# Mask, sign and row maximum of both attentions in one VectorE pass, and the normalisation ahead of the inverse root on GpSimd

## The chip, the cores and the metric

The kernel runs on the eight cores of one Trainium2 chip. Each core computes two of the sixteen sequences with no exchange between cores; the weights are read by all. The metric is the device time of the slowest core in microseconds. Three runs of the kernel before gave 354.00, 353.48 and 355.92, median 354.0.

## The reference

```python
def _forward(x, ...):                        # b, s, d = x.shape: 16, 256, 128; H, HD = 16, 64
    xn = _rmsnorm(x, gamma1)
    q, k = _rope(q, theta), _rope(k, theta)  # from xn @ q_w + q_b, xn @ k_w + k_b
    scores = jnp.einsum('bhqd,bhkd->bhqk', q, k) * scale
    causal = jnp.tril(jnp.ones((s, s), dtype=bool))
    scores = jnp.where(causal, scores, -jnp.inf)
    attn = jax.nn.softmax(scores, axis=-1)
    ctx = jnp.einsum('bhqk,bhkd->bhqd', attn, v)
    attn_out = ctx @ o_w + o_b + xn
    an = _rmsnorm(attn_out, gamma2)
    # router softmax over 31 experts, top 3 as gates; every expert computed densely
    return shared + routed + an + attn_out

x = x + 0.5 * _L0_ffn_ref(_layernorm(x), ...)   # FFN0: attention and experts
x = x + _L0_attn_ref(_layernorm(x), ...)        # RET: retention, 8 heads with decay
x = x + 0.5 * _L0_ffn_ref(_layernorm(x), ...)   # FFN1: as FFN0, same weights
```

The change touches the causal softmax of the two `_forward` calls, 16 heads of 64 each.

## The kernel before

A core holds 512 tokens: two sequences of 256. The program has three layers, FFN0, RET and FFN1, on five in-order engine queues written by hand, joined by counting semaphores (class `Signal`). In a feed-forward layer the attention comes first, in 16 units (`UNITS`); a unit is one pair of heads of one sequence. Units 0 to 7 are the first sequence. Then come the router and 32 experts for each sequence.

The scores of a unit lie in two PSUM banks, one for each head, and the two pairs of banks `S[u % 2]` alternate. Of the causal matrix three blocks of 128 x 128 are kept: columns 0 to 127 are query tile 0 on key tile 0, columns 128 to 255 query tile 1 on key tile 0, columns 256 to 383 query tile 1 on key tile 1. The first and the third lie on the diagonal and need the mask. A query tile q of a head h has its own maximum, so a unit has four: two over 128 columns and two over 256.

What a step `u` of `attention` issues, in the order of each engine's queue:

- PE (L1089 on): masks of unit u (L1037, identity times a table of 0 and -1e30, in bf16, starting the accumulation group); from u = 4 on the transposes of unit u - 3 (L1060) and the context matmuls of unit u - 4 (L1073, L1074); scores of unit u (L1046); the query and key projection of unit u + 3 (`pair`, L985). At u = 12 comes the output projection of the first sequence, at u = 13 the projection of unit 15, at u = 14 and 15 parts of the second sequence's output.
- DVE (L1547 on): reciprocal of the row sums of unit u - 1 (L1550), which waits for ACT's exponentials; negated maxima of unit u (L1555, L1556), which wait for PE's scores; rotation of unit u + 3 (L1531, four instructions of 256 columns). In FFN0 alone, in 12 of the 16 units, one piece of the expert weights is split into its low part (L1434). At u = 14 follow the mean square of the first sequence's attention output (L1584) and its normalisation (L1589).
- ACT (L805 on): copy of the transposed probabilities (L759), copy of the context (L769), in FFN0 the high part of a weight piece (L734), then the four exponentials of unit u with row sums (L775).
- POOL (L622 on): normalisation of the probabilities of unit u - 1 (L631, four instructions), last step of the rotation of unit u + 2 (L585), which also waits for a transfer that swaps neighbouring rows; in FFN0 every fourth weight piece (L568). At u = 14 the inverse root `rsqrt` (L577) of the mean square stands first, ahead of the normalisation of unit 13; the rotation of unit 15 stands behind both.

PE's masks of unit u wait until the exponentials of unit u - 2 have left the bank. Unit 15's projection is late by one step, because it takes the place of the output projection at u = 12, and its rotation on POOL is in step 14.

## Time and profile before

| | |
|---|---|
| runs, us | 354.00, 353.48, 355.92 |
| profiled execution, us | 354.88 |
| its span, slowest core (core 2), us | 353.1 |
| spans of the eight cores, us | 349.1 to 353.1 |
| mean granted clock of the cores | 0.981 to 0.995 |
| busy share PE, DVE, ACT, POOL | 92%, 79%, 72%, 50% |
| chain of waits by engine | PE 50%, DVE 22%, POOL 10% |
| attention of FFN0, us from the span's start | about 19 to 94 |
| attention of FFN1 | about 223 to 289 |

The span is the time between the first and the last instruction; the run's own time is 1.8 us longer. A busy share is an average over stages that have different limits, so the stages are read one by one. Start-to-start distance of two instructions of one engine is what an instruction costs a full engine; its record is longer, since the ends overlap the next one. The granted clock is that of TensorE alone, 1.00 for 2.4 GHz and 0.50 for 1.2 GHz.

### The profile page before, as it was taken

The numbers are of one execution on the slowest core, as the hardware profiler recorded it, in microseconds if no ns is written. First come the engines' busy times: TensorE is split into PE (matmuls) and PEld (weight loads), VectorE is DVE, ScalarE is ACT, GpSimd is POOL, SyncE is SP. The second block draws the span as 40 slices with busy tenths as digits, with TensorE's granted clock in tenths as the row PEclk, the third lists the DMA queues.
The fourth block names the chain that finished last, engine by engine and source line by source line (L and its number), as shares of the span: only waits on it lengthen the run. The fifth ranks groups of instructions, "written<-read, shape, count | busy, mean of one in ns | idle before, by whom it ended". The sixth has DMA issues, their size and how long they took to land.

```text
span 353.1 us, 7784 instructions; the slowest of 8 cores (349.1 to 353.1 us)
## 1 busy us (share of the span) xinstructions
PE 323.9 (92%) x2656; PEld 283.6 (80%) x2656; DVE 277.2 (79%) x785; ACT 255.3 (72%) x718; POOL 177.9 (50%) x276
## 2 busy tenths in 40 slices
PE   7759999997998899989998889899999799999996
PEld 7547788875888798977887788678888678899995
DVE  3899999663497999898699658987874338799895
ACT  3768999774877797763666667787876486788893
POOL 2246899984374342132147663698894527211100
PEclk9998999996999999999999999999999899999999
DMA  6851532420830000000000000222120000000000
GB/s 125 215 190 51 160 122 89 121 92 2 265 145 2 0 4 0 2 1 3 0 0 3 3 0 30 77 76 89 61 92 24 9 0 2 0 4 3 15 2 16
DMA packets 13240, 18.46 MB, mean 52 GB/s; under 512 B 2320, under 2 KB 7312, under 8 KB 13072
## 3 DMA queue, kind: packets, MB, share of 16 engines
q1 hardware_dynamic: 11248, 15.41, 13.6%
q10 hardware_dynamic: 1952, 2.56, 2.7%
q8 instruction: 21, 0.34, 0.4%
q14 instruction: 19, 0.16, 0.2%
HBM read 10.62 MB, written 0.26 MB: 31 GB/s over the span
## 4 chain that ended last, share of the span: by engine, by line
PE 50%; DVE 22%; POOL 10%; issue 7%; ACT 6%; DMA 3%; SPq 1%; ACTq 0%; DVEq 0%; POOLq 0%
PE bank L985 7%; PE scores L985 6%; POOL G L631 5%; DVE gated L1673 5%; PE scores L1046 5%; PE bank L1201 4%; PE bank L1016 4%; DVE V L1669 4%; PE transposes L985 4%; PE transposes L1060 4%; PE scores L1192 3%; PE bank L1073 3%; POOL E L585 3%; PE transposes L1201 3%; DMA G<-in_wv 2%
## 5 line engine op out<-in xcount | busy, mean ns | idle before, releaser
L631 POOL TENSOR_SCALAR G<-G,rinv 128x128 f32<-128x128 f32 (+1 forms) x128 | 55.8, 453 | 17.4 <-DVE rinv L1550 17.4
L1673 DVE TENSOR_TENSOR gated<-V,gated 128x256 fp32r<-128x256 f32 x128 | 61.3, 484 | 0.0
L775 ACT ACTIVATE G<-scores,negm 128x128 f32<-128x128 f32 (+1 forms) x128 | 52.1, 423 | 12.0 <-DVE negm L1556 11.8
L1669 DVE TENSOR_TENSOR V<-V,scores 128x256 f32<-128x256 f32 x124 | 51.0, 413 | 3.0 <-PE scores L1192 1.2
L654 POOL TENSOR_SCALAR gated<-V 128x256 fp32r<-128x256 f32 x30 | 14.9, 498 | 74.3 <-DVE V L1669 71.2
L868 ACT ACTIVATE gated<-V 128x256 fp32r<-128x256 f32 x98 | 40.4, 413 | 15.5 <-DVE V L1669 15.1
L853 ACT ACTIVATE V<-scores,c_cols 128x256 f32<-128x256 f32 x86 | 39.8, 470 | 7.6 <-PE scores L985 5.9
L1192 PE MATMUL scores<-gates,sel 128*128 128x256 f32 x124 | 37.9, 309 | 6.6 <-DVE V L1669 6.4
L1046 PE MATMUL scores<-E 64*128 64x128 f32 x384 | 31.2, 297 | 7.9 <-POOL E L585 5.4
L585 POOL TENSOR_TENSOR E<-E 128x512 f32<-128x512 f32 x27 | 34.4, 1275 | 4.7 <-DMA E<-E 4.4
L1046 PEld LDWEIGHTS scores<-E 64*128 64x128 f32 x384 | 24.9, 193 | 14.1 <-POOL E L585 6.7
L1201 PE MATMUL transposes<-gated,hi_rew 128*128 128x256 f32 x124 | 32.6, 285 | 0.0
L1192 PEld LDWEIGHTS scores<-gates,sel 128*128 128x128 f32 x124 | 23.1, 188 | 11.6 <-DVE V L1669 10.5
L1201 PE MATMUL bank<-gated,hi_rew 128*128 128x256 f32 x124 | 31.6, 288 | 0.1
L759 ACT ACTIVATE PT<-transposes 128x768 f32<-128x768 f32 x32 | 26.2, 819 | 6.1 <-PE transposes L1060 6.1
L1060 PE MATMUL transposes<-c_identf,G 128*128 128x128 f32 x192 | 27.8, 283 | 0.2 <-POOL G L631 0.2
L775 ACT ACTIVATION_READ_ACCUMULATOR G<-scores,negm 128x1 f32 x128 | 26.7, 208 | 0.0
L1555 DVE TENSOR_REDUCE negm<-scores 128x2 f32<-128x256 f32 x32 | 13.3, 415 | 17.0 <-PE scores L1046 16.7
L1531 DVE SCALAR_TENSOR_TENSOR E<-bank,qbh,CS 128x256 f32<-128x256 f32 x50 | 23.9, 478 | 1.5 <-PE bank L985 1.4
L1060 PEld LDWEIGHTS transposes<-c_identf,G 128*128 128x128 f32 x192 | 22.8, 146 | 1.3 <-POOL G L631 0.5
L985 PE MATMUL scores<-actH,hi_rew 128*128 128x256 f32 x84 | 23.9, 284 | 0.0
L1201 PEld LDWEIGHTS bank<-gated,hi_rew 128*128 128x128 f32 x124 | 23.0, 189 | 0.9 <-DVE gated L1673 0.5
(315 smaller groups left out, 1008.6 us busy)
## 6 DMA issues: line engine op xcount, KB each, us to landing
E<-E SPq DMA_DIRECT2D x54, 128.0 KB, 2.0
C<-in_rew SPq DMA_DIRECT2D x4, 256.0 KB, 7.1
C<-in_rew ACTq DMA_DIRECT2D x4, 256.0 KB, 3.0
c_decay<-in_decay SPq DMA_DIRECT2D x1, 1024.0 KB, 8.7
E<-in_rew ACTq DMA_DIRECT2D x3, 256.0 KB, 2.7
G<-in_wv SPq DMA_DIRECT2D x2, 256.0 KB, 7.1
c_ow<-in_ow SPq DMA_DIRECT2D x1, 512.0 KB, 8.3
N<-in_rew ACTq DMA_DIRECT2D x2, 256.0 KB, 2.9
```

The costliest lines, as they stand in the source:

```text
L585: pool.tensor_tensor(dst, dst, swapped, ALU.subtract).then_inc(qk_rot.sem, 1)
L631: last = pool.tensor_scalar(w, w, rinv[:, n % NPB, q, h:h + 1], 1.0, ALU.mult, ALU.mult)
L775: last = act.activation(prob[:, u % NPB, h, a:b], S[u % 2][:, h, a:b], ACT.Exp, bias=negm[:, u % 2, q, h:h + 1], accum_out=rsum[:, u % NPB ...
L853: act.activation(hsb[e % NH], h_ps(e), ACT.Gelu, bias=col("shb1") if k == 0 else col("reb1", k - 1)).then_inc(h_out.sem, 1)
L868: act.activation(gated_hi(e), hsb[e % NH], ACT.Copy).then_inc(hi_out_act.sem, 1)
L985: last = pe.matmul(dst, w if tok is None else y, y if tok is None else w, start=k == 0, stop=k == 2)
L1046: last = pe.matmul(S[u % 2][:, h, at:at + P], qk[r, 0, q_at:q_at + P], qk[r, 1, k_at:k_at + P], start=False, stop=at == 2 * P)
L1060: last = pe.transpose(pt_ps[h][:, q * P:(q + 1) * P], w[:, q * P:(q + 1) * P], W["identf"][:, :])
L1192: pe.matmul(gate_ps(e), sel[:, k - 1:k].broadcast_to((PARTS * SLOT, P)), gT[:, batch[g]], start=True, stop=True).then_inc(gb_acc.sem, 1)
L1201: last = pe.matmul(y_ps[g], weights[n][:, at:at + P], h, start=(k, j) == (0, 0), stop=(k, j) == (EXPERTS, 2))
L1669: dve.tensor_tensor(hsb[e % NH], hsb[e % NH], gate_ps(e), ALU.mult).then_inc(hg_out.sem, 1)
L1673: dve.tensor_tensor(gated_lo(e), hsb[e % NH], gated_hi(e).bitcast(F32), ALU.subtract)\
```

## The change

The mask matmuls and their identity in bf16 go. Each score matmul now starts and ends its own accumulation group. A table `masks` of 256 columns holds 128 columns of zeros and then the causal mask. For each head and query tile one fused instruction adds the table to the block, multiplies by -1, writes the result back to the same place in PSUM, and keeps the running minimum, which is the negated row maximum; the block of query tile 0 takes the table's second half, that of query tile 1 (256 columns) the whole. ACT takes exp(-s' + negm) with scale -1. PE's wait for a free bank moves from ahead of the transposes to ahead of the scores. On POOL the inverse root of step 14 goes behind the normalisation of unit 13.

```diff
--- before.py
+++ after.py
@@ -84,7 +84,8 @@
     "identf": (P, P), "g1row": (P, P), "g2row": (P, P), "obrow": (P, P),
     "cols": (P, 99), "rbrow": (P, SLOT),
 }
-IN_BF16 = {"identb": (P, P), "maskneg": (P, P)}
+IN_BF16 = {"masks": (P, 2 * P)}
+FAR = 3.0e38
 PARTS = 4
 
 
@@ -619,8 +620,6 @@
 
             def attention(layer):
                 for u in range(UNITS + 1):
-                    if u == LAST_PAIR + 1:
-                        rsqrt(layer, 1, 0)
                     if u >= 1:
 
                         n = u - 1
@@ -630,6 +629,8 @@
                                 w = prob[:, n % NPB, h, a:b]
                                 last = pool.tensor_scalar(w, w, rinv[:, n % NPB, q, h:h + 1], 1.0, ALU.mult, ALU.mult)
                         last.then_inc(p_norm.sem, 1)
+                    if u == LAST_PAIR + 1:
+                        rsqrt(layer, 1, 0)
                     for n in (([1, 2] if layer == FFN0 else [2]) if u == 0 else []):
                         rotated(layer, n)
                     for n in made_beside(u - 1):
@@ -707,10 +708,9 @@
 
 
             rsqrt(FFN0, 0, 0)
-            pool.wait_ge(s_identf, 16)
-            pool.tensor_copy(W["identb"][:, :], W["identf"][:, :]).then_inc(s_ready, 1)
+            pool.memset(W["masks"][:, 0:P], 0.0).then_inc(s_ready, 1)
             pool.wait_ge(s_mask, 16)
-            pool.tensor_copy(W["maskneg"][:, :], mask_in).then_inc(s_ready, 1)
+            pool.tensor_copy(W["masks"][:, P:2 * P], mask_in).then_inc(s_ready, 1)
             rsqrt(FFN0, 0, 1)
             rotated(FFN0, 0)
             pool.wait_ge(s_small, 16 * len(small_consts))
@@ -773,7 +773,7 @@
                 for h in range(2):
                     for q, (a, b) in enumerate(((0, P), (P, SC))):
                         last = act.activation(prob[:, u % NPB, h, a:b], S[u % 2][:, h, a:b], ACT.Exp,
-                                              bias=negm[:, u % 2, q, h:h + 1], accum_out=rsum[:, u % NPB, q, h:h + 1])
+                                              bias=negm[:, u % 2, q, h:h + 1], scale=-1.0, accum_out=rsum[:, u % NPB, q, h:h + 1])
                 last.then_inc(p_exp.sem, 1)
 
             def fetch_exp():
@@ -1019,23 +1019,16 @@
                     last.then_inc(o_acc.sem, 1)
 
 
-            def masks(layer, u):
+            def bank_free(layer, u):
                 if u >= 2:
                     pe.wait_ge(p_exp.sem, p_exp.at(layer, u - 1))
                 else:
-                    if layer == FFN0:
-                        pe.wait_ge(s_ready, 2)
                     if layer == FFN0:
                         pe.wait_ge(s_sin, 3)
                     else:
                         pe.wait_ge(v_out.sem, v_out.at(layer, 2 + u))
                     if layer == FFN1 and u == 1:
                         pe.wait_ge(x_new.sem, x_new.at(RET, CB))
-
-                for h in range(2):
-                    diagonal = S[u % 2][:, h, :].rearrange("p (a s) -> p a s", a=2)[:, :, 0:P]
-                    pe.matmul(diagonal, W["identb"][:, :], W["maskneg"][:, :].unsqueeze(1).broadcast_to((P, 2, P)),
-                              start=True, stop=False)
 
             def scores(layer, u):
                 pe.wait_ge(qk_rot.sem, qk_rot.at(layer, u + 1))
@@ -1044,7 +1037,7 @@
                     for h in range(2):
                         r = slice(HD * h, HD * (h + 1))
                         last = pe.matmul(S[u % 2][:, h, at:at + P], qk[r, 0, q_at:q_at + P], qk[r, 1, k_at:k_at + P],
-                                         start=False, stop=at == 2 * P)
+                                         start=True, stop=True)
                 last.then_inc(s_acc.sem, 1)
 
             def turned(layer, n):
@@ -1088,14 +1081,13 @@
 
             def attention(layer):
                 for u in range(UNITS + LAG):
-                    if u < UNITS:
-                        masks(layer, u)
                     if u > LAG:
                         turned(layer, u - LAG)
                         if u == LAG + 1:
                             pe.wait_ge(v_out.sem, v_out.at(layer, 2 * TT))
                         context(layer, u - LAG - 1)
                     if u < UNITS:
+                        bank_free(layer, u)
                         scores(layer, u)
                     if u == LAG:
                         turned(layer, 0)
@@ -1552,9 +1544,15 @@
                         attended(layer, 0)
                     if u < UNITS:
                         dve.wait_ge(s_acc.sem, s_acc.at(layer, u + 1))
-                        dve.tensor_reduce(negm[:, u % 2, 0, :], S[u % 2][:, :, 0:P], AX_X, ALU.max, negate=True)
-                        dve.tensor_reduce(negm[:, u % 2, 1, :], S[u % 2][:, :, P:SC], AX_X, ALU.max, negate=True)\
-                            .then_inc(mx.sem, 1)
+                        if (layer, u) == (FFN0, 0):
+                            dve.wait_ge(s_ready, 2)
+                        for h in range(2):
+                            for q, (a, b) in enumerate(((0, P), (P, SC))):
+                                block = S[u % 2][:, h, a:b]
+                                last = dve.tensor_tensor_reduce(out=block, in0=block, in1=W["masks"][:, P - q * P:2 * P], scale=-1.0,
+                                                                scalar=FAR, op0=ALU.add, op1=ALU.min,
+                                                                accum_out=negm[:, u % 2, q, h:h + 1])
+                        last.then_inc(mx.sem, 1)
                     for n in ([1, 2] if (layer, u) == (FFN0, 0) else []) + made_beside(u):
                         if n == QKS:
                             low_part(layer, 0, 1, col("g1"))
```

On DVE, in step 7 of FFN0's attention (`negm` the negated maxima, `rinv` the reciprocal of the row sums, `s_acc` the scores of a unit, `p_exp` its exponentials), before:

```order
L1550 RECIPROCAL rinv<-rsum 128x4 [waits p_exp]
L1555 TENSOR_REDUCE negm<-scores 128x2 [waits s_acc]
L1556 TENSOR_REDUCE negm<-scores 128x2
L1531 SCALAR_TENSOR_TENSOR E<-bank,qbh,CS 128x256 [waits qk_acc,s_swapped0]
L1531 SCALAR_TENSOR_TENSOR E<-bank,c_cols,CS 128x256
L1531 SCALAR_TENSOR_TENSOR E<-bank,qbh,CS 128x256
L1531 SCALAR_TENSOR_TENSOR E<-bank,c_cols,CS 128x256
L1434 SCALAR_TENSOR_TENSOR lo_rew<-C,hi_rew 128x512 [waits s_hi]
L1550 RECIPROCAL rinv<-rsum 128x4 [waits p_exp]
```

and now:

```order
L1542 RECIPROCAL rinv<-rsum 128x4 [waits p_exp]
L1552 ISA scores,negm<-scores,c_masks 128x128 [waits s_acc]
L1552 ISA negm 128x1
L1552 ISA scores,negm<-scores,c_masks 128x256
L1552 ISA negm 128x1
L1552 ISA scores,negm<-scores,c_masks 128x128
L1552 ISA negm 128x1
L1552 ISA scores,negm<-scores,c_masks 128x256
L1552 ISA negm 128x1
L1523 SCALAR_TENSOR_TENSOR E<-bank,qbh,CS 128x256 [waits qk_acc,s_swapped0]
```

Two reductions have become four fused instructions and four reads of the accumulator, each of them a row of type ISA; the rotation stands behind all eight. DVE has 865 rows for 673, 192 more: 6 for each of 32 units.

On PE, from one projection to the next in FFN0, step 5 (`transposes<-G` the transposed probabilities, `bank<-PT,V` the context), before:

```order
L985 MATMUL bank<-actL,hi_wk 128x256
L1037 MATMUL scores<-c_maskneg,c_identb 128x2x128 [waits p_exp]
L1037 MATMUL scores<-c_maskneg,c_identb 128x2x128
L1060 MATMUL transposes<-c_identf,G 128x128 [waits pt_out,p_norm]
L1060 MATMUL transposes<-c_identf,G 128x128 x5
L1073 MATMUL bank<-PT,V 64x256 [waits c_out,pt_out]
L1074 MATMUL bank<-PT,V 64x128
L1073 MATMUL bank<-PT,V 64x256
L1074 MATMUL bank<-PT,V 64x128
L1046 MATMUL scores<-E 128x128 [waits qk_rot]
L1046 MATMUL scores<-E 128x128 x5
```

and now:

```order
L985 MATMUL bank<-actL,hi_wk 128x256
L1053 MATMUL transposes<-c_identf,G 128x128 [waits pt_out,p_norm]
L1053 MATMUL transposes<-c_identf,G 128x128 x5
L1066 MATMUL bank<-PT,V 64x256 [waits c_out,pt_out]
L1067 MATMUL bank<-PT,V 64x128
L1066 MATMUL bank<-PT,V 64x256
L1067 MATMUL bank<-PT,V 64x128
L1039 MATMUL scores<-E 128x128 [waits qk_rot,p_exp]
L1039 MATMUL scores<-E 128x128 x5
```

The two masks are gone, and the wait for `p_exp` has moved from them to the first score matmul.

On POOL, in FFN0's steps 13 and 14 (`p_inv` the reciprocal, `n_var` the mean square), before:

```order
L631 TENSOR_SCALAR G<-G,rinv 128x128
L631 TENSOR_SCALAR G<-G,rinv 128x256
L577 TENSOR_TENSOR rs<-wv,half_neg 128x2 [waits n_var]
L631 TENSOR_SCALAR G<-G,rinv 128x128 [waits p_inv]
L631 TENSOR_SCALAR G<-G,rinv 128x256
L631 TENSOR_SCALAR G<-G,rinv 128x128
L631 TENSOR_SCALAR G<-G,rinv 128x256
L585 TENSOR_TENSOR E<-E 128x512 [waits s_swapped1,qk_cos]
```

and now:

```order
L630 TENSOR_SCALAR G<-G,rinv 128x128
L630 TENSOR_SCALAR G<-G,rinv 128x256
L630 TENSOR_SCALAR G<-G,rinv 128x128 [waits p_inv]
L630 TENSOR_SCALAR G<-G,rinv 128x256
L630 TENSOR_SCALAR G<-G,rinv 128x128
L630 TENSOR_SCALAR G<-G,rinv 128x256
L578 TENSOR_TENSOR rs<-wv,half_neg 128x2 [waits n_var]
L586 TENSOR_TENSOR E<-E 128x512 [waits s_swapped1,qk_cos]
```

The root `rs` has moved behind the four instructions of normalisation 13, and stays ahead of unit 15's rotation.

## Rows read from the trace of the kernel before

**Rows 1.** Page, part 4, shares of the span by engine
```profile
PE 50%; DVE 22%; POOL 10%; issue 7%; ACT 6%; DMA 3%; SPq 1%; ACTq 0%; DVEq 0%; POOLq 0%
```

**Rows 2.** Windows, core 2: window, length, busy us (instructions) of each engine, clock
```profile
19.10:44.65 25.55, 22.50 (x185) 18.05 (x185) 24.70 (x59) 20.48 (x72) 17.07 (x27) 0.93 0.38 127
44.93:66.19 21.26, 21.05 (x205) 16.91 (x206) 20.09 (x47) 20.40 (x69) 21.26 (x32) 1.00 0.34 110
66.19:76.07 9.88, 9.88 (x95) 8.62 (x96) 5.11 (x13) 5.83 (x21) 9.88 (x17) 1.00 0.28 83
222.70:235.69 12.99, 12.95 (x109) 10.10 (x110) 11.24 (x31) 11.29 (x40) 10.47 (x18) 1.00 0.25 93
235.69:263.47 27.78, 27.78 (x273) 22.61 (x274) 22.44 (x56) 21.98 (x81) 24.65 (x43) 1.00 0.21 78
```

**Rows 3.** Timeline, second attention, PE: start us, length us, engine, line, operation
```profile
246.81 0.39 PE L1037 MATMUL scores<-c_maskneg,c_identb 128*128 128x256 bf16 x2
...
247.04 0.82 PE L1060 MATMUL transposes<-c_identf,G 128*128 128x128 f32 x6
...
250.28 0.39 PE L1037 MATMUL scores<-c_maskneg,c_identb 128*128 128x256 bf16 x2
```

**Rows 4.** Timeline, second attention, DVE, same step
```profile
246.11 0.42 DVE L1555 TENSOR_REDUCE negm<-scores 128x2 f32<-128x256 f32 x1 [0.49 <-PE scores L1046]
246.45 0.68 DVE L1556 TENSOR_REDUCE negm<-scores 128x2 f32<-128x512 f32 x1
247.07 0.48 DVE L1531 SCALAR_TENSOR_TENSOR E<-bank,qbh,CS 128x256 f32<-128x256 f32 x1
...
248.91 0.18 DVE L1550 RECIPROCAL rinv<-rsum 128x4 f32<-128x4 f32 x1 [0.18 <-ACT G L775]
```

**Rows 5.** Timeline, second attention, ACT, same step
```profile
247.16 0.37 ACT L775 ACTIVATE G<-scores,negm 128x128 f32<-128x128 f32 x1 [0.69 <-DVE negm L1556]
247.43 0.19 ACT L775 ACTIVATION_READ_ACCUMULATOR G<-scores,negm 128x1 f32 x1
247.52 0.47 ACT L775 ACTIVATE G<-scores,negm 128x256 f32<-128x256 f32 x1
```

**Rows 6.** Timeline, routing, DVE, small instructions
```profile
92.41 0.09 DVE L1630 MATCH_VALUE_LOAD rest<-E,aff 128x8 f32 x1
92.49 0.18 DVE L1630 MATCH_REPLACE8 rest<-E,aff 128x40 f32<-128x40 f32 x1
```

**Rows 7.** Timeline, end of both attentions, POOL
```profile
78.56 2.13 POOL L631 TENSOR_SCALAR G<-G,rinv 128x128 f32<-128x128 f32 x4
...
274.49 0.71 POOL L577 TENSOR_TENSOR rs<-wv,half_neg 128x2 f32<-128x2 f32 x1 [6.08 <-DVE wv L1584]
...
275.19 1.62 POOL L631 TENSOR_SCALAR G<-G,rinv 128x128 f32<-128x128 f32 x4
...
276.78 1.26 POOL L585 TENSOR_TENSOR E<-E 128x512 f32<-128x512 f32 x1
```

**Rows 8.** Timeline, end of both attentions, DVE pass 14 and PE scores 15
```profile
76.07 0.39 DVE L1555 TENSOR_REDUCE negm<-scores 128x2 f32<-128x256 f32 x1
...
81.98 1.65 PE L1046 MATMUL scores<-E 64*128 64x128 f32 x12 [3.27 <-POOL E L585]
...
273.26 0.42 DVE L1555 TENSOR_REDUCE negm<-scores 128x2 f32<-128x256 f32 x1 [0.49 <-PE scores L1046]
...
278.09 1.25 PE L1046 MATMUL scores<-E 64*128 64x128 f32 x12 [2.11 <-POOL E L585]
```

**Rows 9.** Timeline, end of the second attention, PE of core 0
```profile
277.33 0.94 PE L1046 MATMUL scores<-E 64*128 64x128 f32 x12 [2.12 <-POOL E L585]
...
282.75 0.66 PE L1073 MATMUL bank<-PT,V 128*64 128x256 f32 x4 [0.21 <-ACT C L769]
```

**Rows 10.** Timeline, end of the second attention, PE of core 2
```profile
285.12 0.66 PE L1073 MATMUL bank<-PT,V 128*64 128x256 f32 x4 [0.21 <-ACT C L769]
```

**Rows 11.** Timeline, end of the second attention, ACT of core 2
```profile
282.90 0.36 ACT L775 ACTIVATE G<-scores,negm 128x128 f32<-128x128 f32 x1
```

## The prediction

> **What bounds the kernel now.** I read the page's chain of waits first, to see which engine owns the end [rows 1]: PE 50%, DVE 22%, POOL 10%. Then the busy time by stretch over both attentions [rows 2], because only those are touched. In the second feed-forward layer's attention PE is busy in all 27.78 us between pass 4 and pass 12 ("pass" is here the negated row maximum of one unit, its number the unit's), eight steps at 3.47 us; DVE is busy 22.44 of them. In the first layer's attention DVE also splits weights, and is busy 24.70 of 25.55 us and 20.09 of 21.26 us. So the same added DVE work finds room in one layer and almost none in the other.
>
> Then one step of the second layer on each engine. PE [rows 3]: the mask matmuls start at 246.81, the transposes behind them at 247.04, and the next masks at 250.28: 0.23 us of each 3.47 us step is masks. DVE [rows 4]: the two reductions start at 246.11 and 246.45, the rotation at 247.07: 0.96 us for the pass. ACT [rows 5] begins the exponentials at 247.16, after the whole pass. DVE's reciprocal at 248.91 waits for ACT, and the next pass stands behind it. That gives a loop besides PE's: 246.11 to 248.91 and about 0.10 more for the reciprocal, 2.90 us, 0.57 us under PE's step.
>
> Last, the place where unit 15 is waited for. In the second layer POOL waits for the variance and starts its inverse root at 274.49; behind it stand normalisation 13 (1.62 us) and the rotation of unit 15 (1.26 us), and only then can unit 15's scores run. In the first layer normalisation 13 starts at 78.56 and takes 2.13 [rows 7]. PE sits idle 3.27 and 2.11 us there [rows 8].
>
> **The parts and their price.**
>
> *Masks off PE.* 2 x 32 matmuls go, 0.23 us a step where PE sets the pace, nothing elsewhere. PE's step becomes 3.47 - 0.23 = 3.24 us.
>
> *The pass.* Two reductions become four fused instructions over the same 768 columns, each with an accumulator read behind it: 8 instructions for 2. No row shows either kind on DVE. From [rows 4] 256 columns take 0.34 us start to start and 512 take 0.62, so 0.28 per 256 columns and 0.06 per instruction; four fused ones are 2 x (0.20 + 0.34) = 1.08 us. For the read I take 0.09: ACT's own accumulator read holds its engine from 247.43 to 247.52 [rows 5], and DVE's small 8-column instruction takes 0.08 [rows 6]. The pass is then 1.08 + 4 x 0.09 = 1.44 us, **0.48 more than now**. Lower end: reads free, 1.08, +0.12. Upper end: nothing overlaps, each fused instruction costs the whole record of a rotation instruction, 0.48 for 256 columns [rows 4] and 0.14 less for 128, and each read the 0.18 of a small record [rows 6]: 2 x 0.82 + 4 x 0.18 = 2.36, +1.40. I take the low middle because ACT's accumulating form costs it only the read's own 0.09.
>
> The Trainium skill ("VectorE: DVE Perf Modes", the section on the TRN2 errata) gives an op with a PSUM source 120 cycles on top of its columns, 0.39 us for 256 of them. In [rows 4] it is 0.34. By that page of the Trainium skill, with 0.06 a read, the pass would be 1.54 us as an estimate and the sum some 3 us later. The Trainium skill's "Vector Engine (DVE) Microarchitecture Reference", section 5.2, has about 75 ns of fixed cost also for programs of the fused kind; no row here shows one.
>
> *First layer, added DVE time.* Passes 0 to 5: six times 0.48 = 2.9 us against 0.85 us of idle DVE in the 25.55 us: +2.0. Passes 6 to 11: 20.09 + 2.9 = 23.0 us of DVE work in what was 21.26: +1.7. From pass 12 to 14, 9.88 us: PE is bound by the first output projection, masks off gives -0.23, pass 13 gives +0.48: +0.25. POOL was busy in all of the 21.26 and 9.88 us, but on a backlog that a slower DVE only thins.
>
> *Second layer.* Passes 0 to 3: 11.24 + 4 x 0.48 = 13.2 us against 12.99: +0.2. Then eight steps: the loop is 2.90 + 0.48 = 3.38 us, DVE's own work 3.1, PE's 3.24, so 3.38 for 3.47: -0.75. **Of the 0.23 us that PE gains in a step, DVE and ACT hand back 0.14.** Pass 12 to 14: -0.23 where the projection binds PE, -0.09 in the other step: -0.3.
>
> *POOL's swap.* Normalisation 13 needs only the reciprocal that stands before pass 14, so it now runs during that pass, where POOL waited. Second layer: the root starts 274.49 - 273.26 = 1.23 us behind the start of pass 14; plus 0.48 it is 1.71, plus 0.70 for the root, 1.26 for the rotation and 0.05 to PE: 3.72, where 4.83 stands now (273.26 to 278.09): -1.1. First layer: I keep the longer 2.13 us of its normalisation 13, counted from the reciprocal ahead of pass 14, so the root starts at 2.2 us, and scores 15 at 2.2 + 0.70 + 1.26 + 0.05 = 4.2 us, against 5.91 (76.07 to 81.98): -1.7. What is queued behind the later root is the normalised activations; they are transposed only after scores 15, and 0.4 us late they are still in time. Pass 15 itself is hidden: scores 15 start at 278.09, take 1.25 us and the pass 0.96, so it is done by 280.3, and ACT, held by other work, takes it up at 282.90 [rows 11]. The bank check of PE moves behind the transposes, later than the exponentials it checks: nothing. Start-up: DVE now waits for the mask table instead of PE, but comes to it at 19.1 us, behind weight work: nothing.
>
> Sum so far: first layer 2.0 + 1.7 + 0.25 - 1.7 = +2.25; second 0.2 - 0.75 - 0.3 - 1.1 = -1.95. **Together +0.3 us.**
>
> *The clock.* Behind the 2.11 us of idle PE in the second layer, core 2 falls to half clock and needs 7.03 us from scores 15 to a context matmul (278.09 to 285.12) [rows 10]; core 0, idle 2.12 us, keeps full clock and needs 5.42 [rows 9]. That is 1.6 us. With scores 15 earlier by 1.1 and 1.7 us the two gaps shrink to about 1.2 and 1.6 us. A fall is then less likely, not excluded; bounds 0 and -3.2, and I count one of the two: -1.6.
>
> Total -1.3 us. The profiled execution took 354.9 us (span 353.1), 0.9 above the median of 354.0. So 353.6 against its own, and **352.7 us** against the median.
>
> **Rivals.**
>
> *Slower: the read waits for its pass.* An instruction's record is longer than its spacing: 0.42 against 0.34 for 256 columns [rows 4]. If the accumulator can only be read when the pass has written its end, each fused instruction costs 0.08 more: 1.08 + 4 x 0.08 + 4 x 0.09 = 1.76 us, 0.80 more than now in place of 0.48. Both layers become bound by DVE and its loop with ACT, and 27 of the 32 passes lie on the path: 27 x 0.32 = +8.6, about **361 us**. It decides from a pass of 1.62 us on (4.8 us over my sum), and I am even with the kernel before at 1.49. For it: the read wants a value that the last column of its pass decides. Against it: ACT's pair shows no such wait. Chance 0.27. The Trainium skill's rule that the next op cannot issue until the pipe is empty ("VectorE: DVE Perf Modes", section on the DRAIN) is this rival; for plain ops the rows, with a start before the record's end, speak against it.
>
> *Slower by much: output and input share a PSUM bank.* The fused form writes its block back in place, and no row of DVE does that. At half rate 768 columns cost 0.8 us more in each pass: 27 x 0.8 = 21 us, **374 us**. Chance 0.04.
>
> *Faster.* Reads hide behind the next pass (about 0.04 each, 0.28 in place of 0.48: some 20 passes still count, -4) or the clock holds in both layers (another -1.6): **348.5 us**. Chance 0.20.
>
> *Nothing moves:* what POOL gives in the tails is taken by the waits behind it (the squares on ACT, the transfer for unit 15): +2.8 on my sum, 355.5. Chance 0.09, inside the range.
>
> **How the numbers follow.** The forecast itself has 0.40 (pass 1.36 to 1.52 us, one clock fall more or less: 350 to 355). About 1% (3.5 us) is what a measurement of this kernel can tell from no change. Faster by over 1%, under 350.5: the fast rival and the edge of the forecast, 0.24. Slower, over 357.5: the waiting read, the bank, and some edge, 0.32. Within: 0.44. The range leaves out most of the half-rate case and the far ends: 348.5 to 362.
>
> **What would show it.** Right: passes of 1.4 to 1.5 us start to start, with reads spaced 0.09; steps of 3.4 us in the second layer with PE idle a little in each, 3.7 to 3.9 in the first; scores 15 some 3.7 and 4.2 us behind pass 14; no wait of POOL for the variance ahead of normalisation 13. Wrong: passes over 1.6 us, DVE over 90% busy in both attentions, or a second layer still at 3.47 us with PE never idle. The time is most sensitive to the pass: 0.1 us of it is 2.7 us.

## The result, and the profile after

The changed kernel took 350.8 us (median of 8 runs, 350.2 to 352.2) beside 354.5 for the kernel before: ratio 0.9896, 95% interval 0.9866 to 0.9926, 3.7 us less. Its profiled execution took 351.25, span 349.5 (core 4). The forecast was 352.7 with a range of 348.5 to 362.0; the measured time lies in it, 1.9 us under the forecast and at the edge between "within 1%" and "faster". As a change, -1.3 us was forecast and -3.7 measured.

The chain of waits now (page, part 4) answers to [rows 1]; POOL has fallen from 10% to 3%, DVE has risen from 22% to 28%:

```profile
PE 53%; DVE 28%; ACT 7%; issue 5%; POOL 3%; DMA 2%; SPq 1%; DVEq 0%; ACTq 0%; POOLq 0%
```

Windows of core 4, cut at the same instructions as [rows 2] (columns as there; the first row ends, as there, at the reciprocal ahead of pass 6, the others at passes):

```profile
18.67:47.02 28.35, 23.15 (x183) 18.63 (x184) 27.62 (x94) 21.87 (x74) 18.61 (x29) 0.94 0.37 115
47.11:70.68 23.57, 20.76 (x184) 15.75 (x183) 22.88 (x84) 19.65 (x67) 21.32 (x34) 0.93 0.29 102
70.68:80.27 9.59, 9.59 (x93) 8.40 (x94) 5.46 (x25) 5.81 (x21) 6.46 (x12) 1.00 0.21 65
222.79:236.46 13.67, 13.40 (x101) 10.79 (x102) 12.38 (x54) 10.77 (x39) 10.04 (x16) 0.88 0.23 84
236.46:262.63 26.17, 26.17 (x257) 21.25 (x258) 23.96 (x104) 22.16 (x81) 23.79 (x42) 1.00 0.22 80
```

Twelve steps of the first attention became 2.8 and 2.3 us longer, with DVE at 27.62 of 28.35 and 22.88 of 23.57; eight steps of the second became 1.61 shorter; in the fourth row the granted clock is 0.88. POOL, busy in all of 9.88 us of the third row before, is now busy in 6.46 of 9.59.

The pass, DVE, second attention of core 4, answering to [rows 4]:

```profile
239.62 0.18 DVE L1542 RECIPROCAL rinv<-rsum 128x4 f32<-128x4 f32 x1 [0.28 <-ACT G L775]
239.72 0.29 DVE L1552 CUSTOM_DVE_ANT_0 scores<-scores,c_masks 128x128 f32<-128x128 f32 x1
239.92 0.14 DVE L1552 DVE_READ_ACCUMULATOR2_ANT negm<- 128x1 f32 x1
239.92 0.47 DVE L1552 CUSTOM_DVE_ANT_0 scores<-scores,c_masks 128x256 f32<-128x256 f32 x1
240.30 0.14 DVE L1552 DVE_READ_ACCUMULATOR2_ANT negm<- 128x1 f32 x1
240.30 0.33 DVE L1552 CUSTOM_DVE_ANT_0 scores<-scores,c_masks 128x128 f32<-128x128 f32 x1
240.55 0.14 DVE L1552 DVE_READ_ACCUMULATOR2_ANT negm<- 128x1 f32 x1
240.55 0.47 DVE L1552 CUSTOM_DVE_ANT_0 scores<-scores,c_masks 128x256 f32<-128x256 f32 x1
240.94 0.14 DVE L1552 DVE_READ_ACCUMULATOR2_ANT negm<- 128x1 f32 x1
240.94 0.48 DVE L1523 SCALAR_TENSOR_TENSOR E<-bank,qbh,CS 128x256 f32<-128x256 f32 x1
241.33 0.47 DVE L1523 SCALAR_TENSOR_TENSOR E<-bank,c_cols,CS 128x256 f32<-128x256 f32 x1
...
242.87 0.18 DVE L1542 RECIPROCAL rinv<-rsum 128x4 f32<-128x4 f32 x1 [0.28 <-ACT G L775]
```

Each read starts at the same moment as the next fused instruction, and the rotation starts with the last read: **a read adds no time of its own.** A price hidden in the spacing of the fused instruction can't be told apart, but there is little room for one: a fused instruction of 256 columns with its read takes 0.38 us start to start, a rotation instruction of 256 columns, which has no read, 0.39. The pass is 240.94 - 239.72 = 1.22 us, 0.26 more than before (1.20 to 1.23 in all passes of all cores). The page counts 977 DVE instructions, 785 before. Reciprocals stand 3.25 us apart here and alternate between 3.24 and 3.30.

The tails, POOL and then PE of core 4, answering to [rows 7, 8]; pass 14 starts at 80.27 and 271.99:

```profile
80.44 1.66 POOL L630 TENSOR_SCALAR G<-G,rinv 128x128 f32<-128x128 f32 x4 [3.31 <-DVE rinv L1542]
82.07 0.70 POOL L578 TENSOR_TENSOR rs<-wv,half_neg 128x2 f32<-128x2 f32 x1
82.75 1.26 POOL L586 TENSOR_TENSOR E<-E 128x512 f32<-128x512 f32 x1
```

```profile
84.15 0.94 PE L1039 MATMUL scores<-E 64*128 64x128 f32 x12 [1.63 <-POOL E L586]
...
276.00 0.94 PE L1039 MATMUL scores<-E 64*128 64x128 f32 x12 [1.52 <-POOL E L586]
...
281.42 0.66 PE L1066 MATMUL bank<-PT,V 128*64 128x256 f32 x4 [0.22 <-ACT C L769]
```

Scores 15 come 3.88 and 4.01 us behind pass 14 (5.91 and 4.83 before), the idle stretches are 1.63 and 1.52 us, and from scores 15 to the context matmul it is 5.42 us, the full-clock time of [rows 9].

To see where time went on all cores, both kernels and every experiment are cut at the same events. Medians of the eight cores, us: A first pass to the reciprocal of unit 6, B to that of unit 12, C to scores 15, D to the transposes of the gates; then E to the first pass of FFN1, F to the reciprocal of unit 3, G to that of unit 12, H to scores 15, I to the gates. "fell" counts cores whose clock fell in D, I and F, in the one profiled execution of each kernel.

| kernel | A | B | C | D | E | F | G | H | I | fell |
|---|---|---|---|---|---|---|---|---|---|---|
| before | 28.99 | 20.88 | 12.98 | 11.98 | 128.00 | 12.06 | 31.52 | 11.82 | 12.08 | 8, 5, 0 |
| changed | 31.43 | 22.75 | 9.85 | 10.50 | 128.10 | 13.13 | 29.60 | 10.19 | 10.50 | 2, 0, 4 |
| e1 order only | 29.14 | 20.75 | 11.05 | 10.49 | 127.99 | 12.04 | 31.52 | 10.32 | 10.50 | 0, 0, 0 |
| e2 pass only | 31.90 | 22.76 | 11.74 | 11.84 | 128.07 | 13.16 | 29.60 | 11.69 | 11.84 | 8, 7, 4 |
| e3 fused in FFN1 | 28.82 | 20.63 | 11.16 | 10.50 | 127.99 | 13.08 | 29.54 | 10.19 | 10.49 | 2, 0, 4 |
| e4 filler | 28.65 | 20.96 | 12.99 | 10.49 | 128.00 | 12.04 | 31.52 | 11.82 | 10.49 | 0, 0, 2 |
| e5 low parts early | 31.22 | 21.54 | 11.40 | 11.82 | 128.08 | 12.86 | 29.60 | 10.19 | 10.49 | 5, 0, 3 |
| e6 start filler | 31.81 | 22.77 | 9.39 | 10.50 | 128.11 | 12.87 | 30.33 | 10.19 | 10.49 | 0, 0, 0 |
| e7 no masks | 28.84 | 20.73 | 10.95 | 10.49 | 127.99 | 12.29 | 29.42 | 10.10 | 10.49 | 0, 0, 3 |
| e8 combined | 29.92 | 21.55 | 11.54 | 10.49 | 128.01 | 12.85 | 29.48 | 10.19 | 10.49 | 1, 0, 0 |
| e9 fused from unit 4 | 28.59 | 21.06 | 11.05 | 10.49 | 128.00 | 12.04 | 30.23 | 10.20 | 10.49 | 0, 0, 0 |
| e10 order, cut low parts | 28.62 | 20.63 | 10.93 | 10.50 | 127.97 | 12.04 | 31.52 | 10.32 | 10.49 | 0, 0, 0 |
| e11 changed, cut low parts | 29.40 | 21.62 | 9.43 | 10.49 | 127.98 | 13.50 | 29.59 | 10.19 | 10.50 | 0, 0, 5 |
| e12 one operand | 29.56 | 22.16 | 9.68 | 10.50 | 128.09 | 13.67 | 29.66 | 10.19 | 10.49 | 0, 0, 5 |

F, G and H are cut at reciprocals, and the reciprocal of unit 3 stands 0.93 us ahead of pass 4 in the kernel before, but 0.16 us in the changed kernel where the clock held. So 0.77 us of what F seems to lose and G to gain there is only the place of the cut. From pass to pass, medians of the eight cores, before and changed: passes 0 to 4 of the second attention 12.98 and 13.69 (13.01 on the three cores with neither a fall nor a late transfer), 4 to 12 27.78 and 26.17, 12 to 14 9.79 and 9.35, pass 14 to scores 15 4.84 and 4.00.

### The profile page after: what moved, and what is told of

Same layout as the page of the kernel before. It is cut to its first block, busy times and chain, and to the rows that moved or that the text cites. A ratio compares the mean times of both kernels' runs of the same rounds, so it can differ in the third digit from the quotient of the medians.

```text
span 349.5 us, 7878 instructions; the slowest of 8 cores (344.6 to 349.5 us)
## 1 busy us (share of the span) xinstructions
PE 317.2 (91%) x2592; PEld 277.8 (79%) x2592; DVE 288.8 (83%) x977; ACT 255.7 (73%) x718; POOL 175.7 (50%) x276
## 4 chain that ended last, share of the span: by engine, by line
PE 53%; DVE 28%; ACT 7%; issue 5%; POOL 3%; DMA 2%; SPq 1%; DVEq 0%; ACTq 0%; POOLq 0%
PE bank L985 7%; PE scores L985 7%; PE bank L1016 5%; PE scores L1039 4%; PE bank L1193 4%; DVE E L1523 4%; PE transposes L985 4%; PE transposes L1193 4%; PE scores L1184 4%; DVE gated L1671 4%; PE transposes L1053 3%; PE bank L1066 3%; DVE scores L1552 3%; DVE V L1667 3%; ACT G L775 2%
## 5 line engine op out<-in xcount | busy, mean ns | idle before, releaser
L630 POOL TENSOR_SCALAR G<-G,rinv 128x128 f32<-128x128 f32 (+1 forms) x128 | 52.5, 431 | 23.2 <-DVE rinv L1542 23.2
L1552 DVE CUSTOM_DVE_ANT_0 scores<-scores,c_masks 128x128 f32<-128x128 f32 (+1 forms) x128 | 41.5, 385 | 5.1 <-PE scores L1039 5.0
L985 PE MATMUL scores<-actH,lo_rew 128*128 128x256 f32 x84 | 23.7, 282 | 0.0
```

The source lines that it names most:

```text
L630: last = pool.tensor_scalar(w, w, rinv[:, n % NPB, q, h:h + 1], 1.0, ALU.mult, ALU.mult)
L985: last = pe.matmul(dst, w if tok is None else y, y if tok is None else w, start=k == 0, stop=k == 2)
L1552: last = dve.tensor_tensor_reduce(out=block, in0=block, in1=W["masks"][:, P - q * P:2 * P], scale=-1.0, scalar=FAR, op0=ALU.add, op1=ALU.m ...
```

## The experiments

All ratios are to the kernel before, on the same chip.

**e1, the order alone.** The kernel before with the two moved lines of GpSimd:

```diff
-                    if u == LAST_PAIR + 1:
-                        rsqrt(layer, 1, 0)
                     if u >= 1:
                         ...
+                    if u == LAST_PAIR + 1:
+                        rsqrt(layer, 1, 0)
```

> The kernel before with only GpSimd's order changed: the inverse root of step 14 behind the normalisation of unit 13; masks stay on TensorE, the maxima stay two reductions. Theory A (the order brings the gain, the fused pass costs): unit 15's scores come 1.6 us sooner in the second layer (root at 1.23 us behind pass 14, then 0.70, 1.26, 0.05: 3.2 us in place of 4.83) and 1.7 us sooner in the first (4.2 in place of 5.91); the idle TensorE stretches shrink to 0.5 and 1.6 us and the granted clock no longer falls there, worth about 1.5 us in each layer. Sum 1.6 + 1.7 + 1.5 + 1.6 = 6.4 us less: about 348 us, ratio 0.982, faster than the whole change. Theory B (the masks off TensorE bring it): unit 15 waits for something else once the root is out of its way (the squares on ScalarE, the transfer), scores 15 come at most 0.5 us sooner, and the time is 353 to 354, ratio 0.997 or more.

348.3 us, ratio 0.9827 (0.9792 to 0.9862): theory A. C falls by 1.93 and H by 1.50, and no core falls in D or I. **The two moved lines alone beat the whole change.** POOL's and PE's rows of core 4:

```profile
74.43 3.68 POOL L629 TENSOR_SCALAR G<-G,rinv 128x128 f32<-128x128 f32 x8
78.22 0.71 POOL L577 TENSOR_TENSOR rs<-wv,half_neg 128x2 f32<-128x2 f32 x1
78.90 1.26 POOL L585 TENSOR_TENSOR E<-E 128x512 f32<-128x512 f32 x1
```

```profile
80.22 0.94 PE L1046 MATMUL scores<-E 64*128 64x128 f32 x12 [1.19 <-POOL E L585]
```

Here normalisations 12 and 13 run without a gap (x8); in the changed kernel POOL waits 3.31 us between them.

**e2, the pass alone.** The changed kernel with the old order on GpSimd:

```diff
+                    if u == LAST_PAIR + 1:
+                        rsqrt(layer, 1, 0)
                     if u >= 1:
                         ...
-                    if u == LAST_PAIR + 1:
-                        rsqrt(layer, 1, 0)
```

> The changed kernel with GpSimd's old order: the root of step 14 again ahead of the normalisation of unit 13; the fused pass and the masks off TensorE stay. Theory A: first layer's attention 2.2 us longer than before up to scores 15 (DVE is full there, pass 0.27 us longer), the second layer's start 0.6 longer, its steady steps 1.9 shorter, 0.3 longer between the layers; scores 15 at 4.8 to 5.1 and 5.9 to 6.2 us behind pass 14, the clock falls in both tails as before: +1 to +2 us, about 356, ratio 1.003 to 1.006. Theory B: the gain of the change is kept, 350 to 351 us, ratio 0.990.

357.6 us, ratio 1.0074 (1.0050 to 1.0097): theory A, a little slower than it said. The parts multiply: 0.9827 x 1.0074 = 0.990, the changed kernel's ratio. So the order gives about 6 us and the fused pass takes some 2.5 back.

**e3, the fused pass in the second layer alone,** with the new order.

```diff
+def fused(layer, u):
+    return layer == FFN1
...
-                    if u < UNITS:
+                    if u < UNITS and not fused(layer, u):
                         masks(layer, u)
```

> GpSimd's new order in both layers; the fused pass in the second feed-forward layer alone, the first keeps the mask matmuls and the two reductions. One table of 256 columns holds the identity and the mask in the first layer; its first half is set to zero on GpSimd after the first layer's experts. Theory A (DVE is full in the first layer, so every 0.1 us of pass counts there, and has room in the second): first attention 2 us shorter than in the changed kernel, second as there (steps of 3.27 us): 347 to 348.5 us, ratio 0.980 to 0.983, faster than the changed kernel by 2 to 3 us. Rival (the first layer's attention is not lengthened by the pass; the spread of 61.6 to 65.3 us between cores there is transfers): as the changed kernel, ratio 0.988 to 0.991.

348.0 us, ratio 0.9803 (0.9772 to 0.9835): theory A. A and B are close to those of e1 (28.82, 20.63), G is the changed kernel's (29.54). From the first pass of FFN1 to scores 15 it takes 52.5 us on the four cores where the clock held and 53.1 to 53.4 on the four where it fell, against 53.9 in e1: up to 0.9 us of the 1.4 won goes back there.

**e4, the clock alone.** The kernel before with eight more pairs of mask matmuls ahead of scores 15:

```diff
+                    if u == UNITS - 1:
+                        for _ in range(8):
+                            mask_pair(u)
                     if u < UNITS:
                         scores(layer, u)
```

> The kernel before with 8 more pairs of mask matmuls just ahead of the scores of unit 15 in both feed-forward layers (they add the mask again to blocks that have it; 8 x 0.23 = 1.84 us of TensorE work in idle stretches of 3.27 and 2.11 us). Nothing else moves: scores 15 start at the same distance from pass 14, 5.91 and 4.83 us. Theory A (the fall of the granted clock behind these two idle stretches costs 1.5 us each, and is on the path): the clock stays at 1.00 in both, scores 15 to the gates takes 10.5 us on every core in place of 11.8 to 12.7: 3 us less, 351 us, ratio 0.991. Rival (the fall is hidden behind GpSimd, DVE and ScalarE, or the filler work delays the scores): ratio 0.997 to 1.002.

352.3 us, ratio 0.9919 (0.9890 to 0.9947), 2.9 us by the ratio: theory A. C and H stay (12.99, 11.82), D and I are 10.49 on all eight cores. PE of core 2:

```profile
77.37 1.92 PE L1040 MATMUL scores<-c_maskneg,c_identb 128*128 128x256 bf16 x16
80.76 0.94 PE L1049 MATMUL scores<-E 64*128 64x128 f32 x12 [1.47 <-POOL E L585]
```

Scores 15 take 0.94 us at 2.4 GHz where they took 1.65 in [rows 8]. Work that nobody needs made the kernel faster, so **both falls of the clock lay on the path:** one alone is worth 1.5 or 1.6 us in D or I, not 2.9.

**e5, the low weight parts earlier** in the first layer of the changed kernel:

```diff
+                    if 2 <= u < UNITS and layer == FFN0 and STREAM[u - 1] in LOW_DVE:
+                        low_weights(STREAM[u - 1])
                     for n in ... made_beside(u):
                         rotate(layer, n)
```

> The changed kernel with one instruction moved: in the first feed-forward layer, steps 2 to 15, VectorE's low weight part comes between the fused pass and the rotation, no longer behind the rotation. In the trace of the changed kernel this instruction (512 columns, two operands in SBUF) takes 0.68 us where GpSimd runs its normalisation (one operand), and 1.2 to 2.4 us where it meets GpSimd's two-operand rotation or weight part; its length is 0.55 us plus the overlap. Over one attention that is 4.0 to 4.6 us over 0.68 each on five cores, 0.9 to 1.2 on three, 1.6 to 2.1 in the kernel before. Theory C (VectorE waits for GpSimd there, and that is what the pass costs in the first layer beyond its own 0.27 us a step): moved early it meets the normalisation, takes 0.7 us everywhere, and first pass to scores 15 falls from 63.4 to about 61.5 us; time 348.5 to 349.5, ratio 0.984. Rival D (the length is weight memory or transfers, and moves with the instruction; the first layer is simply VectorE's sum of work, or the rotation, now 0.7 us later, delays scores): same time as the changed kernel, 350.5 to 352, or slower.

351.9 us, ratio 0.9918 (0.9893 to 0.9943): no gain, my expectation missed. First pass to scores 15 became 0.6 us longer (64.15 for 63.55) instead of 2 shorter. The mechanism is there all the same. In the changed kernel, core 1, DVE's low part stands beside POOL's rotation and the instruction behind it; in the kernel before the same piece stood beside the normalisation:

```profile
59.55 1.28 POOL L586 TENSOR_TENSOR E<-E 128x512 f32<-128x512 f32 x1
59.70 2.37 DVE L1426 SCALAR_TENSOR_TENSOR lo_rew<-C,hi_rew 128x512 fp32r<-128x512 f32 x1
60.79 0.74 POOL L598 TENSOR_TENSOR N<-N,c_g1row 128x256 f32<-128x256 f32 x1
```

```profile
55.62 2.09 POOL L631 TENSOR_SCALAR G<-G,rinv 128x128 f32<-128x128 f32 x4
56.53 0.83 DVE L1434 SCALAR_TENSOR_TENSOR lo_rew<-C,hi_rew 128x512 fp32r<-128x512 f32 x1
```

Alone this instruction takes 0.68 us and POOL's four normalisations 1.62. DVE waits until POOL's instructions are through (2.37), and POOL waits for DVE (2.09). The sum of the low parts' extra length, over the 0.68 of each, is 1.4 to 1.9 us per core before; in the changed kernel it is 4.3 to 4.8 on five cores (1, 3, 4, 5, 6) and 0.8 to 1.1 on the other three.

**What the wait costs shows between these cores,** which run the same instructions. A and B together take 49.1 to 50.2 us before, 51.2 to 52.4 on the three cores, where no record is over 1.06 us, and 54.2 to 55.2 on the five, where they reach 2.4. By the medians (49.9, 51.2, 54.5) the pass itself is 1.3 us and the wait 3.3, with 3.4 us more in the records. In e2, whose first layer is the same up to step 13, the one core without long records takes 51.8 and the seven others 53.9 to 55.7. C gives part of it back: first pass to scores 15 is 60.8 in e1, 62.0 on the three cores and 63.9 on the five. This is a comparison between cores and not an edit, and what puts a core into one phase or the other isn't shown.

The Trainium skill ("SBUF — State Buffer", the section on who interferes with whom) states that VectorE with two SBUF operands, or in a two-port mode, and a GpSimd instruction that reads SBUF exclude each other for a whole instruction; these rows agree, and the one-operand form of e12, which waits as well, fits the second case. Moved early, the extra length halved (2.0 to 2.2), but now POOL paid: its normalisations grew back to 2.06,

```profile
65.28 1.29 POOL L586 TENSOR_TENSOR E<-E 128x512 f32<-128x512 f32 x1
66.53 0.72 POOL L601 TENSOR_TENSOR N<-N,c_obrow 128x256 f32<-128x256 f32 x1
67.24 2.06 POOL L630 TENSOR_SCALAR G<-G,rinv 128x128 f32<-128x128 f32 x4
69.27 1.27 POOL L586 TENSOR_TENSOR E<-E 128x512 f32<-128x512 f32 x1
```

and POOL, full there, gave B's 1.2 us back in C (9.85 to 11.40), behind which five cores fell again in D.

**e6, the clock at the second layer's start.** The changed kernel, the matmuls of unit 3 issued twice in FFN1:

```diff
-                for c, wn in enumerate(...):
+                for c, wn in list(enumerate(...)) * (2 if (layer, u) == (FFN1, made_beside(0)[-1]) else 1):
                     last = product(bank[:, c, :], wn, hp * P, (hp + 1) * P, act=batch[g])
```

> The changed kernel with the six query and key matmuls of unit 3 issued twice in the second feed-forward layer, before the 1.56 us in which TensorE waits for the normalised input (0.82 us more work in it; same result, nothing else moves). Theory A: TensorE's granted clock fell behind this wait on cores 0, 3, 4 and 5 of the changed kernel, since without masks the wait is 1.56 and no longer 1.34 us; there the first four steps take 13.2 to 13.6 us, on the others 12.64. With 0.82 us filled the clock stays at 1.00 on all eight, the first four steps take 12.65: 0.5 to 1 us less on the slowest core, ratio 0.986 to 0.988. Rival (the falls come by chance or the difference between cores is GpSimd's transfer): some cores still show over 13.0 us, ratio 0.9885 to 0.9905.

351.1 us, ratio 0.9889 (0.9862 to 0.9915), in the rival's range and not to be told from the changed kernel. The rows of the fall, PE of core 4 and, for the same matmul, of core 1 in the changed kernel:

```profile
222.76 0.49 PE L991 MATMUL bank<-c_identf,N 128*128 128x128 f32 x2 [1.56 <-DVE N L1452]
...
226.01 0.63 PE L985 MATMUL bank<-hi_wv,actH 128*128 128x512 f32 x1
```

```profile
220.78 0.49 PE L991 MATMUL bank<-c_identf,N 128*128 128x128 f32 x2 [1.55 <-DVE N L1452]
...
223.39 0.40 PE L985 MATMUL bank<-hi_wv,actH 128*128 128x512 f32 x1
```

With the filler the clock stays at 1.00 on all eight cores there, which is theory A, and F falls to 12.87. But on five cores a step of 4.2 us appears in G, where POOL waits for the transfer that swaps the rows of a unit:

```profile
228.01 1.26 POOL L586 TENSOR_TENSOR E<-E 128x512 f32<-128x512 f32 x1 [2.26 <-DMA E<-E]
```

The changed kernel has such a step in G on core 2 alone; on cores 0 and 3 POOL waits 2.06 and 2.31 us for a transfer earlier, in F. Why the transfer is late, and why more often now, stays open.

**e7, the price of the masks.** e1 without the mask matmuls and with the plain reductions; the causal mask is left out of the computation:

```diff
-                for h in range(2):
-                    diagonal = S[u % 2][:, h, :]...
-                    pe.matmul(diagonal, W["identb"][:, :], ..., start=True, stop=False)
```

> The kernel before with GpSimd's new order and without the mask matmuls; the two plain reductions stay, and the mask is left out of the computation, so that this prices the mask matmuls alone. Theory A (masks cost TensorE 0.23 us a step where TensorE sets the pace, nothing in the first layer, where VectorE does): second layer's steady step 3.24 us in place of 3.475, first layer's attention within 0.3 us of the 60.8 us of the reordered kernel; 2.5 to 3 us less than that kernel: 345.5 us, ratio 0.975. The fused pass, which buys the same, then costs the rest. Rival E (the masks are hidden in part: the loop through VectorE and ScalarE takes over at once): the steady step stays over 3.35 us, ratio 0.979 or more. A third outcome, a first layer that gets shorter by over 1 us, would say that masks count there as well.

346.6 us, ratio 0.9769 (0.9748 to 0.9789): theory A, though by the ratios it is 2.1 us under e1 and not 2.5 to 3. A to C are those of e1, masks cost nothing in the first layer. From pass 4 to pass 12 it takes 25.92 us, 3.24 a step, and the fused pass, 0.26 us longer, 26.17, 3.27 a step: in steady steps it is nearly free. At the start it isn't: passes 0 to 4 take 12.5 us on four cores here, 13.01 with the fused pass where the clock held and 12.98 before, so that there the longer pass takes back all that the masks give. Three cores fell in F although nothing but the masks is gone: TensorE comes 0.23 us sooner to the same wait.

**e8, all of it together:** e3 with the edits of e5 and e6.

```diff
+    return layer == FFN1                                   # fused, as in e3
+                        low_weights(STREAM[u - 1])         # ahead of the rotation, as in e5
+                ... * (2 if (layer, u) == (FFN1, made_beside(0)[-1]) else 1)   # as in e6
```

> GpSimd's new order; fused pass in the second feed-forward layer alone; low weight parts early in the first layer; the six matmuls of unit 3 issued twice at the second layer's start. If theories A and C hold, each gain adds: the fused-in-second-layer kernel ran at 347.97 us; 1 us from the low parts (1.2 to 2.1 us of waiting in them, not all on the path), 0.6 to 1 from the clock at the second layer's start: 346 us, ratio 0.975. If they don't add (another engine takes over in the first layer): 347.5 to 348, ratio 0.980.

350.6 us, ratio 0.9873 (0.9842 to 0.9905): they don't add, and it is slower than either expectation, 2.6 us over e3. F is 12.85 on every core with the clock at 1.00 and G 29.48, but the low parts, moved early, cost the first layer 2 us (A 29.92, B 21.55, C 11.54), and first pass to scores 15 is 66.8 us on core 2, 5.8 over e3's median.

**e9, fused only where DVE has room.** e3 with another condition, and the zeros set in step 3:

```diff
-    return layer == FFN1
+    return layer == FFN1 and u >= 4
```

> GpSimd's new order; the fused pass only from unit 4 of the second feed-forward layer on; the first layer and units 0 to 3 of the second keep mask matmuls and reductions. The identity's half of the table is set to zero on GpSimd in step 3. The steady steps measured 3.475 us with masks and 3.27 without, whether the pass was 0.96 or 1.23 us long, and the first four steps of the second layer 12.05 us in the kernel before and 12.85 (clock held) to 13.8 in the changed one. Theory A (the fused pass pays only where VectorE has room, and at the layer's start it has none): first four steps 12.05 again, steps 4 to 12 29.5 to 29.8, scores 15 10.2 behind; about 2 us less than the reordered kernel (348.3), 346.3, ratio 0.977. Rival (what the start loses comes back at step 4, as a wait of 0.9 us for unit 5's transfer that some cores of the changed kernel show): 347.3 to 348, ratio 0.980 or more, no better than with the fused pass in the whole second layer.

347.7 us, ratio 0.9805 (0.9779 to 0.9831): the time is the rival's, 1.4 us over theory A's. F is 12.04 with no fall, and G has one step of 4.08 us (30.23), which is the place of the cut again: the reciprocals move nearer to their passes there, while pass 3 to pass 4 takes 3.71 us, as in the kernel before. The transfer that the rival named isn't in it. From first pass to scores 15 it takes 52.5 us on all eight cores, what e3 takes on its four cores where the clock held. So the plain form in the first four steps gains nothing by itself; it only comes without the fall, and the time is e3's.

**e10 and e11, the low parts cut** to 32 columns, in e1 and in the changed kernel:

```diff
+                if piece in STREAM:
+                    dve.tensor_scalar(LO[n][:, a:a + 32], HI[n][:, a:a + 32].bitcast(F32), 0.0, None, ALU.mult)
```

> The kernel before with GpSimd's new order, and VectorE's low weight parts of the first layer cut to 32 columns with one operand (the rest of these parts is left out and stays zero, set at the start by GpSimd, which makes the start some us later): the partner of the next run, with 0.6 us less VectorE work in 12 steps and without its waits for GpSimd. Theory C: first pass to scores 15 1 us or more under the 60.8 us of the full kernel if VectorE's waits were on the path, and at 60 to 61 if GpSimd sets the pace there. The total time is not to be compared, its start is longer.

> The changed kernel with the same cut of the low weight parts. Theory C (of the 2.7 us that the pass costs in the first layer, most is waiting of the low weight parts for GpSimd, which a step longer by 0.27 us has moved beside GpSimd's two-operand instructions): without them the first layer differs from the partner by 0 to 0.8 us from first pass to scores 15, steps 3 to 6 by under 0.8 in place of 1.85. Rival F (it is the pass's own work, which ScalarE and GpSimd wait for in every step): the difference stays 2.3 us or more.

Ratios 0.9927 (0.9901 to 0.9953) and 0.9927 (0.9904 to 0.9950), which say nothing of the layer because of the longer start. First pass to scores 15 is 60.3 and 60.9 us: the difference between fused and plain pass is 0.6 us, where it is 63.6 - 60.8 = 2.8 with full low parts. Theory C, and not rival F. But cutting them takes away DVE's work as well as its waiting, so these two alone don't separate the two; the cores under e5 do.

**e12, one operand instead of two,** the low part left out of the computation. The changed kernel with

```diff
+                if piece in STREAM:
+                    dve.tensor_scalar(like_raw(piece, LO[n][:, a:b]), raw_of(piece), 0.0, None, ALU.mult)
```

> The changed kernel with VectorE's low weight parts of the first layer as an instruction with one operand in SBUF in place of two, same 512 columns written (it writes zeros: the low part of these weights is left out of the computation). It tells two readings of theory C apart. C1 (VectorE and GpSimd shut each other out only where VectorE reads two operands in SBUF): no record of it is stretched beside GpSimd's rotation, GpSimd's normalisation takes 1.62 us in every step, and first pass to scores 15 falls from 63.6 to 61 to 61.8 us. C2 (the wait goes with any VectorE instruction from SBUF to SBUF): records of 1.3 to 2.4 us stay, and 63.5 us. C3 (GpSimd is no part of it, VectorE's own sum of work sets the first layer): records at their bare length everywhere and still 63 to 63.6 us, unless the bare length itself is shorter than 0.68; then the layer gets shorter by no more than that saves.

348.3 us, ratio 0.9811 (0.9768 to 0.9855), first pass to scores 15 61.7. The bare record is 0.42, 3 us less DVE work over the layer, and the layer is 1.9 shorter: the value that C1 named, and not C2's 63.5, but C3 allows it too, so the time alone decides nothing. The records do, and they are C2's: beside POOL the instruction still grows, to 0.99 where 0.70 us overlap and to 2.11 where 1.86 do. Two of its cores have no record over 0.63; they take 59.8 and 59.9 us from first pass to scores 15, the six others 61.7 to 62.5.

```profile
38.17 0.99 DVE L1427 TENSOR_SCALAR lo_rew<-C 128x512 fp32r<-128x512 f32 x1
...
45.15 0.45 DVE L1427 TENSOR_SCALAR lo_rew<-E 128x512 fp32r<-128x512 f32 x1
```

## Why the prediction came out as it did

The time fell in the range, with steps that missed in opposite directions, and that the first twelve steps of the first layer came out as forecast is luck: the pass was taken too long, and a wait that was not in the sum filled the difference. Most of the 2.4 us between the -1.3 forecast and the -3.7 measured is the second fall of the clock (1.5) and passes 12 to 14 of the first layer (1.0). Step by step:

- **The pass: mis-sized.** +0.48 was taken, +0.26 measured. Start to start the fused instructions take 0.20, 0.38, 0.25 and 0.38 us, 0.14 more in sum than was read from [rows 4]; the reads, taken at 0.09 each from ACT, add nothing of their own. The slower rival (a read that waits) and the PSUM rival did not come: an in-place block of 256 columns takes 0.38.
- **First layer, passes 0 to 11:** forecast +2.0 and +1.7; from pass 0 to 6 and from 6 to 12 the medians are +1.9 and +1.9 (A and B +2.4 and +1.9). The size was right for a wrong reason: with the pass as measured the same sum gives 6 x 0.26 - 0.85 = 0.7 and 20.09 + 1.56 - 21.26 = 0.4. The rest is the low parts (e10, e11), whose records hold about 2.9 us more of waiting for POOL on five cores; the prediction did not have that wait, although [rows 2] showed both engines full there. Between the cores of the changed kernel it is worth 3.3 us in A and B, and the pass itself 1.3. "0.1 us of the pass is 2.7 us" falls with it: a step's phase against POOL mattered more than its length (e5, e10 with e11).
- **Pass 12 to scores 15:** forecast +0.25 and -1.7; measured -0.8 up to pass 14 and -2.0 behind it, and C is -3.1. The order gives 1.9 (e1); the other 1.2 is given back, by the rows where POOL had a backlog: it is busy 6.46 of 9.59 us there on core 4, and was busy in all of it before, so that the loss of A and B is partly paid here.
- **Second layer's start:** forecast +0.2; passes 0 to 4 are +0.03 on the three cores where nothing else happened, +0.7 to +1.2 on the four where the clock fell (two of these with a late transfer as well) and +0.9 on core 2, with a late transfer alone. The fall was looked for in the wrong place: the prediction had falls only in the tails, and removing PE's masks had made the wait at the start 1.56 in place of 1.34 us. With the wait filled to 0.84 no core fell (e6).
- **Steady steps: mis-sized.** Forecast 3.38 us, measured 3.27; -0.75 was forecast for the eight steps from pass 4 to pass 12, -1.61 measured. The loop of DVE and ACT, 2.90 us plus 0.26, stays under PE's own step of 3.24 (e7), so DVE and ACT hand back 0.03 of PE's gain and not 0.14.
- **Tails:** H is -1.6 against -1.4 (-0.3 and -1.1); by passes -0.4 and -0.8. The order was priced at 1.7 and 1.1 and gave 1.9 and 1.5 by itself (e1); in the second layer the rest of the change takes 0.65 of the 1.5 back (pass 14 to scores 15 is 4.00 us, 3.35 in e1).
- **The clock: mis-counted.** One fall of 1.6 was counted, on the argument that gaps of 1.2 and 1.6 us might still be enough. Both are gone on most cores, D and I by 1.5 and 1.6; e4 puts them at 2.9 us together, nearly half of what e1 gains.
- **The named signs:** one sign of being wrong did show, DVE over 90% busy in both attentions (23.96 of 26.17 us in the steady steps of core 4), but PE is never idle in these steps, so the sign didn't tell the two cases apart. "PE idle a little in each" didn't show either.

On the slowest cores (core 2 before, core 4 after) the pieces are -0.4 up to the first pass, +2.6 for A to C, -2.3 for D, +0.2 for E, +1.3, -1.9, -1.6 and -1.6 for F to I: -3.7, the measured difference.

**Better than both:** e1, e3 and e9 are 348.3, 348.0 and 347.7 us, intervals overlapping. The two moved lines of e1 are enough for nearly all of it.

## What to carry to other kernels

An edit that fuses work onto a busy engine and one that reorders a queue should be run apart: here the small one gave all the gain, and the large one took 2.5 us of it back. Before DVE's step is made longer beside a full POOL, look for DVE instructions whose records exceed their bare length, because the phase between the two engines is part of the price. And an idle stretch of PE costs its own length plus what the clock does behind it; eight pairs of useless matmuls show in one run whether that is on the path.

## What the runs showed of the hardware

- A DVE accumulator read has a 0.14 us record and starts together with the instruction behind it, fused or plain. The fused instruction in place in PSUM takes 0.20 to 0.25 us start to start for 128 columns and 0.38 for 256.
- A DVE instruction of 512 columns and POOL's exclude each other: 0.68 us becomes 1.68 with 1.13 of overlap and 2.37 with 1.87; four POOL instructions of 1.62 become 2.06 to 2.09. It holds for two SBUF operands (e5) and for the one-operand form that takes 0.42 (e12).
- Behind 3.3 us of idle TensorE all eight cores went to 1.2 GHz, behind 2.1 five, behind 1.62 to 1.75 two of the eight, behind 1.56 at the second layer's start four in the changed kernel, behind 1.31 to 1.36 at the same place none before and two in e4, and behind 1.2 to 1.55 and 0.6 in e1's tails none. The length of the idle stretch doesn't settle it alone: behind 1.96 to 2.0 us five cores fell in e5, behind 1.81 to 1.97 none of three in e10, and at the second layer's start cores 0, 3, 4 and 5 fell in the changed kernel, 2, 3 and 4 in e7, behind idle stretches that differ by 0.05 us at most.
